# Adapter norm and top-2 mixture of experts on one core: a shorter batch pipeline, wide float16 one-hots, weights loaded over two queues, gates gathered apart, and waits per split piece

**Profiler page.** The page is one execution under the profiler, slowest core; times in us unless marked ns, Lnnn a source line. Parts: engine busy times, 40 slices in busy tenths (PEclk is TensorE's granted clock), DMA queues, the critical chain, the costliest instruction groups (busy, mean ns, idle before and its releaser), DMA issues.

```text
span 338.3 us, 9932 instructions
## 1 busy us (share of the span) xinstructions
PE 288.3 (85%) x3469; PEld 255.8 (76%) x3470; DVE 220.5 (65%) x432; ACT 152.6 (45%) x253; POOL 129.5 (38%) x118
## 2 busy tenths in 40 slices
PE   3899898658148999999999999999999999999930
PEld 2457698527047979888989989888898999999920
DVE  2078937893657877868687777778687656565610
ACT  3159724000525464655656474556555444343410
POOL 3047850104000354544435353454445535353330
PEclk9999859955659999999999999999999999999995
DMA  5999999961700123232222323232322332333211
GB/s 161 262 342 430 426 403 409 412 218 50 279 0 2 34 50 50 43 53 35 51 43 49 47 47 47 37 47 43 50 45 47 63 50 49 50 47 47 33 16 16
DMA packets 18319, 38.80 MB, mean 115 GB/s; under 512 B 4706, under 2 KB 14818, under 8 KB 17090
## 3 DMA queue, kind: packets, MB, share of 16 engines
q1 hardware_dynamic: 8738, 27.99, 21.6%
q0 software_dynamic: 7488, 10.39, 19.6%
q10 hardware_dynamic: 2064, 0.07, 0.3%
HBM read 31.16 MB, written 9.50 MB: 120 GB/s over the span
## 4 chain that ended last, share of the span: by engine, by line
PE 56%; DVE 18%; issue 9%; ACT 5%; DVEq 3%; ACTq 3%; DMA 2%; SPq 1%; POOL 0%; POOLq 0%
PE bank L700 27%; PE bank L714 19%; PE bank L613 4%; DVE row_region L948 3%; ACT store L523 2%; DVE store L935 2%; ACTq L314 2%; DVE cond_region L880 2%; PE bank L685 2%; DVE cond_region L881 1%; DVEq L314 1%; PE bank L603 1%; DMA store<-in_x 1%; ACT xs_region L529 1%; DVE store L751 1%
## 5 line engine op out<-in xcount | busy, mean ns | idle before, releaser
L700 PE MATMUL bank<-xs_region,store 128*128 128x128 f16 x1872 | 112.4, 220 | 10.7 <-issue 5.6
L700 PEld LDWEIGHTS bank<-xs_region,store 128*128 x1872 | 106.7, 99 | 17.4 <-issue 16.6
L714 PE MATMUL bank<-store 128*128 x936 | 108.4, 273 | 0.0
L714 PEld LDWEIGHTS bank<-store 128*128 128x128 f16 x936 | 89.7, 98 | 10.2
L434 POOL DMA_INDIRECT xs_region<-xn_dram,gather_idx x39 | 38.5, 987 | 135.5 <-ACT row_region L543 120.9
L441 POOL DMA_INDIRECT out_rows<-row_region,scatter_idx x39 | 65.2, 1673 | 24.4 <-issue 10.4
L948 DVE SCALAR_TENSOR_TENSOR row_region<-bank,undo_up,b1s_sb 128x512 f32<-128x512 f32 x78 | 56.1, 748 | 22.3 <-PE bank L700 20.1
L536 ACT ACTIVATE store<-row_region 128x512 f16<-128x512 f32 x78 | 49.1, 630 | 34.6 <-DVE row_region L948 33.7
L935 DVE SCALAR_TENSOR_TENSOR store<-store,scale x32 | 41.1, 1284 | 35.5 <-ACT store L523 34.0
L955 DVE SCALAR_TENSOR_TENSOR store<-row_region,store 128x512 f16<-128x512 f32 x78 | 53.6, 699 | 2.2
L543 ACT ACTIVATE row_region<-row_region,xs_region 128x256 f32<-128x256 f32 x39 | 19.8, 508 | 77.8 <-DVE row_region L962 77.8
(11 more groups left out here) (130 smaller groups left out, 181.8 us busy)
## 6 DMA issues: line engine op xcount, KB each, us to landing
store<-in_w SPq DMA_DIRECT2D x8, 2048.0 KB, 17.4
store<-in_x SPq DMA_DIRECT2D x8, 256.0 KB, 4.5
cond_region<-in_c_norm SPq DMA_DIRECT2D x8, 256.0 KB, 4.8
xn_dram<-xs_region SPq DMA_DIRECT2D x8, 256.0 KB, 13.0
cond_region<-in_c_w SPq DMA_DIRECT2D x8, 192.5 KB, 3.7
cond_region<-in_b SPq DMA_DIRECT2D x1, 1024.0 KB, 18.0
xs_region<-xn_dram,gather_idx POOLq DMA_INDIRECT x39, 2.8
out_rows<-row_region,scatter_idx POOLq DMA_INDIRECT x39, 3.9
```

The lines of the kernel that those rows point to most:

```text
L700: mm = pe.matmul(ps_h[slot][n][:, c], weights(pair[w], w, k * F + (n * FC // 2 + c) * P, P), xgt[:, slot, a, k], start=j == 0, stop=j == l ...
L714: mm = pe.matmul(ps_y[slot], ht[:, slot, a, c], weights(pair[w], w, W1N + c * D, D), start=c == 0 and a == HI and w == HIGH_AT, stop=c == ...
```

**Old kernel.**

- median of 3 runs: 338.57 us (338.36 to 342.17)
- profiled execution: 340.11 us, its span 338.3 us
- mean granted TensorE clock: 0.926
- PE busy: 288.3 us (85%)
- DVE busy: 220.5 us (65%)
- ACT busy: 152.6 us (45%)
- POOL busy: 129.5 us (38%)

**Task.**

```python
def reference(x, itok_B_0_8, ...):            # x: (8, 256, 256); itok: (8,), one language per batch
    w1, w2 = W1[itok], W2[itok]               # adapter: (8, 256, 64), (8, 64, 256)
    h = relu(einsum('bsh,bha->bsa', x, w1) + b1[itok][:, None, :])
    a = x + einsum('bsa,bah->bsh', h, w2) + b2[itok][:, None, :]
    mean, var = mean(a, -1), mean((a - mean)**2, -1)
    xn = (a - mean) * rsqrt(var + 1e-5) * gamma[itok][:, None, :] + beta[itok][:, None, :]
    flat = xn.reshape(-1, 256)                # 2048 tokens
    logits = flat @ W_router + b_router       # 8 experts
    top_vals, top_idx = top_k(logits, 2)
    gates = softmax over the two chosen logits, 0 elsewhere
    y = 0
    for e in range(8):                        # W1: (8, 256, 1024), W2: (8, 1024, 256)
        y += (relu(flat @ W1[e] + b1[e]) @ W2[e] + b2[e]) * gates[:, e:e+1]
    return x + y.reshape(8, 256, 256)
```

**Change tried.**

- Batch pipeline: the stages of a batch lie at most four apart instead of six. Mean and variance come from sums accumulated by the addition on VectorE and by a Square on ScalarE; centring with gamma and normalising with beta are two VectorE passes for each 128x256 tile, and GpSimd no longer takes part. Batches' adapters come as two smaller loads, with a semaphore each.
- Loads: ScalarE's queue loads the small constants and experts 0 to 2, SyncE's x, the adapters and experts 3 to 7; each expert comes in two halves. GpSimd's queue stores the normalised rows.
- TensorE runs 16 extra matmuls on the identity before its first work, and the Gram matmuls are dealt out by half experts. Those of experts 5 to 7 stand behind the table.
- Routing: the one-hots are made for eight token tiles at once, in float16, as 12 wide instructions. The denominator of the gates comes ahead of the counts; the number lists come behind the table.
- Rows are dealt to partitions as p * 16 + t instead of t * 128 + p.
- Gates lie in a DRAM tensor of their own and are gathered by a second indirect DMA for each tile.
- First splits: TensorE waits for each low piece where it needs it, the columns of W1 lie by chunk, and the undo factors come behind two low pieces.

```diff
+        iota_lane = sb("iota_lane", [P, P, TG], F16)
+        iota_tile = sb("iota_tile", [P, COLS, TG], F16)
+        tok1 = sb("tok1", [P, NT], F16)
...
+        at_lane = take([TOP, 2, P, TG], F16)
+        in_tile = take([2, COLS, TG], F16)
+        put = take([TOP, 2, COLS, TG], F16)
...
+        PIECES_FIRST = PIECES
+        EARLY = 3
         ALL_PIECES = E * PIECES
-        LAST = 6
+        FIRST_STAGE, LAST_STAGE = -2, B + 1
...
+                sp.dma_start(cw[:, b, 0:CW1], c_w1[one].rearrange("l p n -> p (l n)")).then_inc(down_in[b], 16)
+                sp.dma_start(cw[0:A + 1, b, CW1:], c_w2[one].rearrange("l a n -> a (l n)")).then_inc(up_in[b], 16)
+                sp.dma_start(cnorm[:, b], c_norm[one].broadcast_to([P, 2 * D])).then_inc(norm_in[b], 16)
             def load_expert(e):
-                sp.dma_start(raw[:, e], w12[e]).then_inc(raw_in[e], 16)
-            def store_rows(b):
-                sp.wait_ge(rows_low, b + 1)
-                sp.dma_start(xn_rows[b][:, :, 0:D], xs_words[:, b]).then_inc(xn_stored, 16)
+                for w in range(2):
+                    cols = slice(w * W1N, (w + 1) * W1N)
+                    sp.dma_start(raw[:, e, cols], w12[e, :, cols]).then_inc(raw_in[w][e], 16)
...
             for b in range(B):
+                load_adapter(b)
                 if b >= 2:
                     load_rows(b)
-                load_adapter(b)
-                if b == 2:
-                    sp.dma_start(wr_sb[:], w_router.rearrange("(k p) e -> p k e", p=P)).then_inc(router_in, 16)
-                    sp.dma_start(br_sb[:], b_router.broadcast_to([P, E])).then_inc(router_in, 16)
-            for e in range(4):
+            for e in range(EARLY, E):
...
+            def store_rows(b):
+                pool.wait_ge(rows_low, b + 1)
+                pool.dma_start(xn_rows[:, b * TPB:(b + 1) * TPB], xs_words[:, b]).then_inc(xn_stored, 16)
+            for b in range(B - 1):
+                store_rows(b)
...
+            def gather_gates(t):
+                pool.indirect_dma_start(
+                    out=gate_of[:, t % RING], out_offset=None, in_=gates_dram,
+                    in_offset=bass.IndirectOffsetOnAxis(ap=gather_idx[:, t:t + 1], axis=0)).then_inc(gate_in[t % RING], 16)
...
             for t in range(RING):
                 gather(t)
+            pool.wait_ge(gates_stored, 16)
+            for t in range(RING):
+                gather_gates(t)
             pool.wait_ge(scatter_ready, 1)
             pool.wait_ge(out_init, 32)
             for t in range(TILES):
                 pool.wait_ge(y_ready, t + 1)
                 if t + RING < TILES:
                     gather(t + RING)
+                    gather_gates(t + RING)
                 scatter(t)
...
+            def square(b):
+                act.wait_ge(mean_ready, b + 1)
+                after(act, std_ready, b - 1)
+                for s in range(TPB):
+                    last = act.activation(ps_junk[s], x_sb[:, b, s], ACT.Square, bias=neg_mean[:, b % 2, s:s + 1],
+                                          accum_out=squares[:, b % 2, s:s + 1])
+                last.then_inc(squares_ready, 1)
             def deviation(b):
-                act.wait_ge(var_ready, b + 1)
+                act.wait_ge(squares_ready, b + 1)
                 after(act, rstd_ready, b - 1)
-                act.activation(std[:, b % 2], mv[:, b % 2, :, 1], ACT.Sqrt, bias=eps[:]).then_inc(std_ready, 1)
-            def normalise(b):
-                act.wait_ge(shift_ready, b + 1)
-                for s in range(TPB):
-                    last = act.activation(x_sb[:, b, s], x_sb[:, b, s], ACT.Identity, bias=shift[:, b % 2, s:s + 1],
-                                          scale=rstd[:, b % 2, s:s + 1])
-                last.then_inc(normalised, 1)
+                act.activation(std[:, b % 2], squares[:, b % 2], ACT.Sqrt, bias=eps[:], scale=1.0 / D).then_inc(std_ready, 1)
...
+            load_expert(0)
             act.wait_ge(consts, CONSTS)
...
-            for j in range(B + LAST):
-                stages(j, (normalise, 4), (deviation, 3), (rows_t, 0), (adapter_hidden, 1), (norm_rows_t, 5), (rows_hi, 5))
+            for j in range(FIRST_STAGE, LAST_STAGE):
+                stages(j, (norm_rows_t, 1), (square, 0), (deviation, 0), (adapter_hidden, -1), (rows_t, -2), (rows_hi, 1))
+                if j in (1, 4):
+                    load_expert(1 + j // 4)
...
+            regions[0] = number(act, RANK_LOW, 0), number(act, RANK_HIGH, 0)
+            rows_copy(0)
             act.wait_ge(scale_ready, 1)
-            for n in range(PIECES):
-                weights_high(n)
-            rows_copy(0)
+            weights_high(0)
+            weights_high(1)
             rows_copy(1)
-            weights_high(PIECES)
+            weights_high(2)
+            weights_high(3)
...
+            def gram(e, w):
+                g, j = divmod(e, 2)
+                pe.wait_ge(raw_in[w][e], 16)
+                top_half = raw[:, e].bitcast(BF16).rearrange("p (n h) -> p n h", h=2)[:, :, 1]
+                for c in range(w * W1N, (w + 1) * W1N, P):
+                    mm = pe.matmul(ps_gram[g][:, j, w], top_half[:, c:c + P], top_half[:, c:c + P],
+                                   start=c == w * W1N, stop=c == (w + 1) * W1N - P)
+                if j == 1 and w == 1:
+                    mm.then_inc(gram_mm, 1)
+            pe.wait_ge(ident_ready, 1)
+            for n in range(WARM_UP):
+                pe.matmul(bank[2][:, 0:2 * P], ident_bits[:, 0:P], ident_bits[:], start=True, stop=True)
             pe.wait_ge(consts, CONSTS)
-            for j in range(B + LAST):
-                if j == LAST:
-                    pe.wait_ge(router_in, 32)
-                stages(j, (rows_t, 0), (adapter_hidden, 1), (adapted, 2), (norm_rows_t, 5), (route, 6))
-                if j == 0:
+            for j in range(FIRST_STAGE, B - 1):
+                stages(j, (adapted, 0), (norm_rows_t, 1), (adapter_hidden, -1))
+                if j == -1:
                     pe.wait_ge(bounds_sq, 1)
                     pe.matmul(ps_sq[:, E], ones[:], sq_sum[:, E], start=True, stop=True).then_inc(bounds_mm, 1)
-                if j == B + 2:
-                    gram(0)
-            gram(1)
+                if j == 1:
+                    pe.wait_ge(router_in, 32)
+                stages(j, (route, 1), (rows_t, -2))
+            adapted(B - 1)
+            norm_rows_t(B - 2)
+            gram(0, 0)
+            route(B - 2)
+            gram(0, 1)
+            norm_rows_t(B - 1)
+            gram(1, 0)
+            route(B - 1)
+            gram(1, 1)
+            pe.wait_ge(xt_ready, B)
+            for e, w in ((2, 0), (2, 1), (3, 0)):
+                gram(e, w)
...
+            for e, w in ((3, 1), (4, 0), (4, 1)):
+                gram(e, w)
             for c in range(TOP):
                 for t in range(NT):
-                    pe.wait_ge(block_ready, c * NT + t + 1)
-                    mm = pe.matmul(ps_tab, at_lane[:, c, t], put[:, c, t], start=c == 0 and t == 0,
+                    pe.wait_ge(block_ready, c * 2 + t // TG + 1)
+                    mm = pe.matmul(ps_tab, at_lane[:, c, t // TG, :, t % TG], put[:, c, t // TG, :, t % TG], start=c == 0 and t == 0,
                                    stop=c == TOP - 1 and t == NT - 1)
-                if c == 0:
-                    pe.wait_ge(found_ready, 1)
-                    for n in range(4):
-                        lists = pe.matmul(ps_found[:, n], found_h[:, n:n + 1], ident_h[:, 0:COLS], start=True, stop=True)
-                    lists.then_inc(found_mm, 1)
             mm.then_inc(table_mm, 1)
-            gram(3)
+            pe.wait_ge(found_ready, 1)
+            for n in range(4):
+                mm = pe.matmul(ps_found[:, n], found_h[:, n:n + 1], ident_h[:, 0:COLS], start=True, stop=True)
+            mm.then_inc(found_mm, 1)
+            for e in (5, 6, 7):
+                for w in range(2):
+                    gram(e, w)
...
+                    if low_pieces is not None:
+                        pe.wait_ge(w_low, low_pieces - 1 + n)
...
+                for s in range(TPB):
+                    last = dve.scalar_tensor_tensor(x_sb[:, b, s], ps_ad[b % 2][:, s], 1.0, x_sb[:, b, s], ALU.mult, ALU.add,
+                                                    accum_out=sums[:, b % 2, s:s + 1])
+                last.then_inc(sum_ready, 1)
                 dve.wait_ge(sum_ready, b + 1)
-                after(dve, var_ready, b)
+                after(dve, squares_ready, b - 1)
+                dve.tensor_scalar(neg_mean[:, b % 2], sums[:, b % 2], -1.0 / D, None, ALU.mult).then_inc(mean_ready, 1)
+            def centre(b):
+                dve.wait_ge(mean_ready, b + 1)
+                dve.wait_ge(norm_in[b], 16)
                 for s in range(TPB):
-                    last = dve.bn_stats(stats[:, s], x_sb[:, b, s])
-                last.then_inc(stats_ready, 1)
```

(121 more changed lines are left out.)

208 lines of the change are left out of this document (86 added, 122 removed).

**After the run.** Change in run time: -5.0%.

The changed kernel took 322.99 us (median of 4, 322.40 to 324.24) against 340.37 us for the kernel before in the same comparison. The ratio is 0.9495, with a 95% interval of 0.9416 to 0.9575: faster by 5%. The forecast was 323 us. (Medians are over all runs of a kernel and the ratios leave out a run that is over 1.5% slower than the fastest of its kernel; only with the narrow one-hots put back does that move a median by much, 330.92 with and 329.47 without it.) The profiled execution has a span of 320.9 us, against 338.3 us before.

The account below looks back on a forecast made before the run. TensorE was taken as nearly full in the expert stage, so the gain had to come from the serial front: 338.6 - 8.4 (last norm bound) - 6.8 (to third up projection) = 323.4; predicted 323 us, range 314 to 331.

Parts of the forecast that it names:

- the serial front: Batch pipeline, routing, gram bounds and first weight splits, before TensorE runs nearly unbroken: the whole gain must come from there.
- The last norm bound would come 8.4 us sooner: End of the gram bounds: the last norm bound comes near 76 us instead of 84.44, 8.4 us off.
- The logits would end 6 us sooner: Batch pipeline: from a first sum near 11.5 us, eight batches of roughly 4.5 us end the logits near 49, not 55.
- The wide one-hots would take 4 to 8 us: Routing: twelve wide float16 one-hots cost 4 to 8 us, not 9.2 + 7.9; with serial small work, about 5 us off.
- Three experts' Gram matmuls behind the table instead of two would cost 3 us: Last gram groups, after routing: three experts instead of two follow the table, 3 us lost.
- From there to the third up projection 6.8 us would be saved: First splits, from last norm bound to third up projection: about 17.5 us instead of 24.35 by waiting per piece, 6.8 off.
- Nothing would move in the tiles: Steady expert stage: TensorE is busy 97.92 of 100 us and its matmuls stay, so little moves there.
- The gate gathers would hide in GpSimd's waits: Expert tiles: one extra roughly 1 us GpSimd instruction per tile hides, as GpSimd was waiting some 3 us per tile.
- Two load queues only shift which weights come first: Weight loads: two queues change only the order of the weights; the bytes stay near 25 MB.

**Why the prediction was right in its total and off in its terms.**

The main cause of the gain is that the serial front got 16.2 us shorter: the third up projection, from which TensorE runs nearly unbroken, starts at 92.62 us instead of 108.79, and the tiles behind it take as long as before (215.8 against 215.7 us). The forecast put the gain there, at 15.2 us, and came out at 323 us; the changed kernel took 322.99. The agreement to a tenth is luck. The kernel was made faster by 17.4 us and not by 15.2, but the forecast took its 15.2 from 338.6 us, and the kernel before took 340.37 us when the two were compared. Inside, an unforeseen gain of 4.0 us and a loss of 2.7 us at the end, and a term that was too small and one that was too large, partly cancel.

- **The last norm bound would come 8.4 us sooner: it came 10.4 us sooner** (74.00 instead of 84.44). The three parts of the term, 6 and 5 off and 3 lost, add up to 8.0; the 8.4 were the difference of two landmarks. Inside this term:
  - *The logits would end 6 us sooner, because batches start near 11.5 us and take 4.5 us each on VectorE.* They ended 4.1 us sooner, and both steps failed. The first sum came at 16.30 us, as before the change (16.34), because the first batch's adapter weights took 7.9 us to land while an expert of 2 MB was being loaded over the other queue; with that expert issued later the first sum came at 12.92 us. The batches then came every 4.04 us and not every 4.5, and not on VectorE's account: TensorE was busy 21.95 of the 22 us from 20 to 42 us. What shortened this part is its tail. From the last sum to the last router matmuls it is now 6.1 us (44.59 to 50.64); before it was 15.1 us (39.64 to 54.70), of which 5.8 were Gram matmuls that stood ahead of the last router matmuls. The batches themselves got slower: their first sums lay 3.3 us apart before (16.34 to 39.64 us for seven steps). The 4.1 us are of one pair of traces. In five traces with each batch stage, the old one took 37.1 to 38.9 us from the first sum to the last router matmuls and the new one 34.3 to 36.4, so the stage is shorter; but the first sum came at 14.0 to 16.3 us in the old order of loads and at 16.3 to 17.6 in the new, which takes part of that back, and the ends, 51.1 to 55.2 and 50.6 to 54.0 us, overlap.
  - *The wide one-hots would take 4 to 8 us, and the move of small work would leave 5 us.* The twelve instructions took 4.4 us (60.72 to 65.10). With the narrow ones put back, the bound came 8.0 us later, 7.1 of them in this stretch, and the kernel took 330.92 us (329.47 in the traced execution). The narrow ones are charged 17.1 us busy in the kernel before, yet one pair starts 0.36 us after the other, 11.5 us for all 32: the busy columns of short instructions overlap, and the starts are what counts. The wide ones win twice, by fewer starts and by their rate: 685 ns for 1024 elements and 320 ns for 320 make 0.52 ns for each element, where float32 operands of the same operation show 1.0 ns (419 ns for 256, 291 to 294 for 128). The Trainium skill, VectorE: DVE Perf Modes, section "The perf-mode tier table", gives a tensor_tensor on bf16 operands in SBUF twice its float32 rate; this trace agrees for float16.
  - *Three experts' Gram matmuls behind the table instead of two would cost 3 us.* They cost 0.9: 96 of them took 7.04 us, 64 before 6.11. That is small because they took 73 ns each and the 64 took 95, at a mean granted clock of 0.78 and 0.58. In the kernel before with only 70 memsets added, which leave these matmuls alone, the same 64 took 4.88 us at 0.75, so at a like clock the third expert costs 2.2 us by these rows, nearer to the forecast.
- **From there to the third up projection 6.8 us would be saved: 5.7 were** (18.62 instead of 24.35). The mechanism is shown: with the first splits in their old order the stretch was 24.1 us and the kernel took 330.01 us. TensorE gave a part back: it was busy 5.16 of the 7 us from 85 to 92 us, and then ran that projection in 4.21 us, in a window (92 to 100 us) with a mean granted clock of 0.79, between the two levels of 1.2 and 2.4 GHz; the next one took 2.68.
- **Nothing would move in the tiles: right.** With the first splits in their old order, putting the waits for four pieces back in the later tiles too changed nothing (329.94 against 330.01 us).
- **The gate gathers would hide in GpSimd's waits: right in the tiles, wrong at the end.** There a scatter leaves about 1.3 us later behind its add of b2 (293.44 - 289.48 = 3.96 us, before 308.22 - 305.54 = 2.68), and TensorE never waits for it. But the last scatter left 6.0 us instead of 3.3 us after its add. Each scatter waits for the one ahead of it to land, and the four behind the last gather come close upon one another. Before, three of these four were released by ScalarE's output and only the last by a landing, at 327.07 us. In the changed kernel the first of the four left 4.3 us after its add of b2, 2.0 of them in a wait with no releaser in the trace, and took 5.35 us to land; the second and the last waited for a landing (304.65 and 313.69 us). With the gates apart as the only change to the kernel before, the last scatter left 5.1 us after its add. What the 2.0 us are stays open.
- **No term for the end of the program: 4.0 us were won there.** The span ended 7.2 us after the last DMA packet before and 3.0 us after it in the changed kernel. The gates gathered apart, alone, removed these 4.2 us, and the kernel before went from 341.10 to 335.40 us; so did a second gather of the same rows that nobody reads (340.99 to 336.95). In both, the last scatter left 1.8 and 1.5 us later, so that the end as a whole got 2.4 and 2.6 us shorter, and the rest of the 5.7 and 4.0 us lies ahead of it, unexplained; 70 more GpSimd instructions that are no DMAs did not (341.10 to 340.39, a ratio of 0.9998). Why more gathers shorten the end is open.
- **"Two load queues only shift which weights come first": too short.** The late first sum above is one case: an expert on the second queue held up the first batch's adapter. With only the one-hots changed in the kernel before, the Gram matmuls of the last expert waited until 72.25 us for weights whose load had been queued behind the stores of rows, which cost TensorE 1.1 us; 5.1 us were won in the routing stretch instead of about 7, the rest of the shortfall being slower Gram matmuls. The changed kernel issues its last expert at about 33 us, on a queue that stores no rows. It was not run with the old order of loads, so what the new order is worth in it is argued and not measured.

The warm-up matmuls did nothing: without them the kernel took 322.24 us. Of the front's 16.2 us, about 7 are the one-hots and 5.5 the first splits, by putting each back. The remaining 4 are put down to the batch stage's shorter tail by two traces alone: no run puts the old batch stage back, and executions of one batch stage differ by 3 to 4 us in where it ends. The dealing of rows to partitions was not tried by itself.

**What to carry to other kernels.**

Put landmarks on the chain (the last matmul of a stage, the last reduction that frees the next) and read every stretch between them in both traces up to the end of the span: a total that agrees can hide two errors of 3 to 4 us. Price a run of short instructions by how far apart their starts lie, not by their busy column. Before moving a large load forward on a second queue, look at which small loads the first batch waits for: here the first took 7.9 us to land, and delaying the large one moved the wait to a later small load (11.6 us).

**What the runs showed of the hardware that was not expected.**

- The time from the last DMA packet to the end of the span was 7.2 us in three kernels with 78 indirect DMAs on GpSimd (39 gathers, 39 scatters) and 3.0 us in the eight with 39 more. As the last scatter leaves 1.5 to 2.7 us later in those with more, the time from the last add of b2 to the end fell from 13.8 to 14.0 us to between 11.2 and 12.5. No row shows what runs in that gap.
- In the first 20 us the granted clock of a window did not tell how long TensorE's matmuls took. With the 16 matmuls at the very start it was a mean of 0.57, 0.52 and 0.50 from 11 to 20 us in three kernels and 1.00 in another, and 1.00 without them; the first four adapter matmuls took 1.97 us in all five. In the changed kernel four such matmuls took 1.01 us from 20.78 us on.
- The landing of the first small adapter load varied from 7.9 to 9.3 us between executions of kernels that load alike, and moved the first sum with it, from 16.30 to 17.64 us.
